# Ternary weight quantisation in the turned layout, with group sums from a matmul, inside a fused Perceiver layer

### What is the reference?

```python
def ternary_quant(w_fp32, g=64):
    w = w_fp32.astype(jnp.bfloat16)
    w_g = w.reshape(-1, g)
    scale = jnp.clip(jnp.mean(jnp.abs(w_g), axis=-1, keepdims=True), 1e-08, None)
    q = jnp.clip(jnp.round(w_g / scale), -1, 1)
    w_hat = (q * scale).reshape(w.shape)
    return w + jax.lax.stop_gradient(w_hat - w)

def ffn(x, w_gate_up, w_proj):            # (4096, 512), (512, 2048)
    gate, up = jnp.split(jnp.einsum('bsd,hd->bsh', x, ternary_quant(w_gate_up)), 2, axis=-1)
    return jnp.einsum('bsh,dh->bsd', rms_norm(silu(gate) * up), ternary_quant(w_proj))

x = x + cross_attention(layernorm(x), ctx, mask, ...)   # 16 heads of 128, 4 kv heads, 4096 context rows
x = x + differential_attention(layernorm(x), ...)
x = x + ffn(layernorm(x), w_gate_up, w_proj)
```

### Which lines change?

The host hands over each weight piece already turned, so that the 64 weights of a group lie along partitions. ScalarE's absolute values (the tile `tbig`) go to TensorE, where one matmul with a 128 x 128 block matrix of ones gives every element its group's sum in PSUM. VectorE scales that to a 128 x 512 tile and compares in one instruction with the limit folded in. The reduction, the two 128 x 8 operations, the four transposes of the finished piece and ScalarE's copy of it are gone; `tr` is stored directly, from two buffers. The stages' lags move.

```diff
-    ternary_lag = {"Qa": 2, "Qb": 6, "Qc": 7, "Qd": 8, "Qe": 11, "Qf": 13}
+    ternary_lag = {"Qa": 2, "Qb": 6, "Qc": 7, "Qd": 9, "Qe": 12, "Qf": 13}
...
@@ tensor
-                elif what == "Qf":
-                    pe.wait_ge(tr_done, i + 1)
-                    wait_free(v_free, trT_done, i + 1)
-                    for c in range(DC):
-                        last = nc.tensor.transpose(ps_v[:, :].bitcast(BF16)[:, c * P:(c + 1) * P],
-                                                   tr[:, c * P:(c + 1) * P], ident16[:, :])
-                    last.then_inc(trT_ps, 1)
+                elif what == "Qc":
+                    pe.wait_ge(tabsolute_done, i + 1)
+                    wait_free(v_free, tscale_done, i + 1)
+                    if i == 0:
+                        pe.wait_ge(blocks_done, 3)
+                    nc.tensor.matmul(ps_v[:, :], blocks[:, :], tbig[:, :], start=True, stop=True).then_inc(tsum_ps, 1)
@@ scalar (above it, unchanged: Qb waits for that_done of the piece before, then Abs into tbig, Sign into tsign)
-                elif what == "Qf":
-                    act.wait_ge(trT_ps, i + 1)
-                    if i >= 2:
-                        act.wait_ge(t_stored[i % 2], i // 2 * 16)
-                    nc.scalar.copy(trT[:, i % 2, :], ps_v[:, :].bitcast(BF16)[:, 0:BANK]).then_inc(trT_done, 1)
@@ vector
-                elif what == "Qb":
...
-                    nc.vector.tensor_reduce(tabs[:, :], grouped(tw16[:, i % 3, :]), AX.X, ALU.add,
-                                            apply_absolute_value=True).then_inc(tabs_done, 1)
...
-                    nc.vector.tensor_scalar(tscale[:, slot, :], tabs[:, :], 1.0 / QG, 1e-8, ALU.mult, ALU.max)\
+                elif what == "Qc":
+
+                    dve.wait_ge(tsum_ps, i + 1)
+                    if i >= 1:
+                        dve.wait_ge(tmag_done, i)
+                    nc.vector.tensor_scalar(tscale[:, :], ps_v[:, :], 1.0 / QG, 1e-8, ALU.mult, ALU.max)\
                       .then_inc(tscale_done, 1)
+                elif what == "Qd":
                     dve.wait_ge(tscale_done, i + 1)
-                    nc.vector.tensor_scalar(tlimit[:, :], tscale[:, slot, :], 257.0 / 512.0, None, ALU.mult)\
-                      .then_inc(tlimit_done, 1)
-                elif what == "Qc":
...
-                    nc.vector.tensor_tensor(grouped(tbig[:, :]), grouped(tbig[:, :]), over_group(tlimit[:, :]),
-                                            ALU.is_gt).then_inc(tbig_done, 1)
+                    nc.vector.scalar_tensor_tensor(tbig[:, :], tscale[:, :], 257.0 / 512.0, tbig[:, :], ALU.mult,
+                                                   ALU.is_lt).then_inc(tbig_done, 1)
                 elif what == "Qe":
                     dve.wait_ge(tdelta_done, i + 1)
-                    if i >= 1:
-                        dve.wait_ge(trT_ps, i)
-                    nc.vector.tensor_tensor(tr[:, :], tw16[:, i % 3, :], that[:, :], ALU.add).then_inc(tr_done, 1)
+                    if i >= 2:
+                        dve.wait_ge(t_stored[i % 2], i // 2 * 16)
+                    nc.vector.tensor_tensor(tr[:, i % 2, :], tw16[:, i % 3, :], that[:, :], ALU.add).then_inc(tr_done, 1)
@@ gpsimd (Qd; the products with the sign and the subtraction behind it are unchanged)
                     pool.wait_ge(tbig_done, i + 1)
                     if i >= 1:
                         pool.wait_ge(tr_done, i)
-                    nc.gpsimd.tensor_tensor(grouped(that[:, :]), grouped(tbig[:, :]),
-                                            over_group(tscale[:, slot, :]), ALU.mult).then_inc(tmag_done, 1)
+                    nc.gpsimd.tensor_tensor(that[:, :], tbig[:, :], tscale[:, :], ALU.mult).then_inc(tmag_done, 1)
@@ host
-        "ffn_w": np.concatenate([np.asarray(L0_ffn_w_gate_up).reshape(GU_PIECES, P, D), proj.reshape(-1, P, BANK)]),
+        "ffn_w": np.concatenate([np.asarray(L0_ffn_w_gate_up).reshape(GU_PIECES, P, D), proj.reshape(-1, P, BANK)])
+        .reshape(PIECES, P, DC, P).transpose(0, 3, 2, 1).reshape(PIECES, P, BANK),
```

More of the change, by code:

```diff
@@ L258, in cross_attention_stage @@
         tsign = m.sb("tsign", [P, BANK], BF16)
-        tabs = m.sb("tabs", [P, NG])
-        tscale = m.sb("tscale", [P, 2, NG], BF16)
-        tlimit = m.sb("tlimit", [P, NG])
+        tscale = m.sb("tscale", [P, BANK], BF16)
+        blocks = m.sb("blocks", [P, P], BF16)
         tbig = m.sb("tbig", [P, BANK], BF16)
         that = m.sb("that", [P, BANK], BF16)
-        tr = m.sb("tr", [P, BANK], BF16)
-        trT = m.sb("trT", [P, 2, BANK], BF16)
+        tr = m.sb("tr", [P, 2, BANK], BF16)
         ps_s = [m.ps(f"ps_s{i}") for i in range(2)]
@@ L371, in cross_attention_stage @@
         tabsolute_done = m.sem("tabsolute_done")
-        tabs_done = m.sem("tabs_done")
+        blocks_done = m.sem("blocks_done")
+        tsum_ps = m.sem("tsum_ps")
         tscale_done = m.sem("tscale_done")
-        tlimit_done = m.sem("tlimit_done")
         tbig_done = m.sem("tbig_done")
@@ L379, in cross_attention_stage @@
         tr_done = m.sem("tr_done")
-        trT_ps = m.sem("trT_ps")
-        trT_done = m.sem("trT_done")
         t_stored = [m.sem(f"t_stored{i}") for i in range(2)]
@@ L389, in over_heads @@
             return a.unsqueeze(2).to_broadcast([P, GROUP, HD])
[L391 to L395, removed]
         @block.sync
@@ L482, in _ @@
                 elif what == "Qf":
-                    sp.wait_ge(trT_done, i + 1)
-                    sp.dma_start(ternary_dram[i], trT[:, i % 2, :]).then_inc(t_stored[i % 2], 16)
+                    sp.wait_ge(tr_done, i + 1)
+                    sp.dma_start(ternary_dram[i], tr[:, i % 2, :]).then_inc(t_stored[i % 2], 16)
                 elif what == "P" and i % 2 == 1 and i + 1 < NH:
@@ L956, in _ @@
                                             ALU.subtract).then_inc(pT_lo_done, 1)
-                elif what == "Qb":
-                    slot = i % 2
-                    dve.wait_ge(tw16_done, i + 1)
-                    nc.vector.tensor_reduce(tabs[:, :], grouped(tw16[:, i % 3, :]), AX.X, ALU.add,
-                                            apply_absolute_value=True).then_inc(tabs_done, 1)
-                    dve.wait_ge(tabs_done, i + 1)
+                elif what == "Qc":
+                    dve.wait_ge(tsum_ps, i + 1)
                     if i >= 1:
                         dve.wait_ge(tmag_done, i)
-                    nc.vector.tensor_scalar(tscale[:, slot, :], tabs[:, :], 1.0 / QG, 1e-8, ALU.mult, ALU.max)\
+                    nc.vector.tensor_scalar(tscale[:, :], ps_v[:, :], 1.0 / QG, 1e-8, ALU.mult, ALU.max)\
                       .then_inc(tscale_done, 1)
+                elif what == "Qd":
                     dve.wait_ge(tscale_done, i + 1)
-                    nc.vector.tensor_scalar(tlimit[:, :], tscale[:, slot, :], 257.0 / 512.0, None, ALU.mult)\
-                      .then_inc(tlimit_done, 1)
-                elif what == "Qc":
-                    dve.wait_ge(tlimit_done, i + 1)
-                    dve.wait_ge(tabsolute_done, i + 1)
-                    nc.vector.tensor_tensor(grouped(tbig[:, :]), grouped(tbig[:, :]), over_group(tlimit[:, :]),
-                                            ALU.is_gt).then_inc(tbig_done, 1)
+                    nc.vector.scalar_tensor_tensor(tbig[:, :], tscale[:, :], 257.0 / 512.0, tbig[:, :], ALU.mult,
+                                                   ALU.is_lt).then_inc(tbig_done, 1)
                 elif what == "Qe":
                     dve.wait_ge(tdelta_done, i + 1)
-                    if i >= 1:
-                        dve.wait_ge(trT_ps, i)
-                    nc.vector.tensor_tensor(tr[:, :], tw16[:, i % 3, :], that[:, :], ALU.add).then_inc(tr_done, 1)
+                    if i >= 2:
+                        dve.wait_ge(t_stored[i % 2], i // 2 * 16)
+                    nc.vector.tensor_tensor(tr[:, i % 2, :], tw16[:, i % 3, :], that[:, :], ALU.add).then_inc(tr_done, 1)
                 elif what == "P":
@@ L1067, in _ @@
             nc.gpsimd.memset(max_old[:, :, :], HUGE).then_inc(init_done, 1)
+            nc.gpsimd.memset(blocks[:, :], 0.0).then_inc(blocks_done, 1)
+            pool.wait_ge(blocks_done, 1)
+            for half in range(2):
+                nc.gpsimd.memset(blocks[half * QG:(half + 1) * QG, half * QG:(half + 1) * QG], 1.0)\
+                  .then_inc(blocks_done, 1)
             pool.wait_ge(ready, 5)
+            pool.wait_ge(blocks_done, 3)
             for t in range(QT):
```

### Where does the old version spend its time?

The page is one execution under the profiler, slowest core; times in us unless marked ns, Lnnn a source line. Parts: engine busy times, 40 slices in busy tenths (PEclk is TensorE's granted clock), DMA queues, the critical chain, the costliest instruction groups (busy, mean ns, idle before and its releaser), DMA issues. The chain is left out here.

```text
span 930.9 us, 15226 instructions; the slowest of 8 cores (908.8 to 930.9 us)
## 1 busy us (share of the span) xinstructions
PE 867.8 (93%) x4964; PEld 684.4 (74%) x4964; DVE 680.7 (73%) x1608; ACT 514.0 (55%) x1064; POOL 382.9 (41%) x468
## 2 busy tenths in 40 slices
PE   5789999999999999999999999989999999999997
PEld 4568687777776777777777777767777777776785
DVE  5565689998775899997758999977588787552335
ACT  3354368777443787784427878744276666522312
POOL 2266115665661366657623656576231100100310
PEclk9899999999999999999999999999999999999589
DMA  9515122234120132331202322321012221302700
GB/s 254 175 57 203 35 67 70 74 93 141 35 63 29 63 97 63 97 120 62 63 12 71 95 74 81 107 92 40 23 57 74 92 68 46 121 17 66 252 2 7
DMA packets 41775, 75.87 MB, mean 81 GB/s; under 512 B 4512, under 2 KB 16800, under 8 KB 40544
## 3 DMA queue, kind: packets, MB, share of 16 engines
q1 hardware_dynamic: 41696, 74.89, 25.6%
HBM read 64.26 MB, written 10.62 MB: 80 GB/s over the span
## 5 line engine op out<-in xcount | busy, mean ns | idle before, releaser
L776 ACT CAST x_pT_hi<-x_ps_pT 128x512 fp32r<-128x512 f32 x256 | 149.6, 584 | 134.8 <-PE x_ps_oT L609 123.0
L584 PE MATMUL x_ps_s<-x_kT_hi,x_q 128*128 128x512 f32 x512 | 209.2, 414 | 13.1 <-DVE x_max_new L940 10.4
L955 DVE TENSOR_TENSOR x_pT_lo<-x_ps_pT,x_pT_hi 128x512 fp32r<-128x512 f32 x256 | 175.5, 687 | 47.3 <-ACT x_pT_hi L776 45.4
L597 PE MATMUL x_ps_pT<-all_ident,all_p 128*128 128x128 f32 x1024 | 153.8, 273 | 4.9 <-DVE x_pT_lo L955 4.9
L597 PEld LDWEIGHTS x_ps_pT<-all_ident,all_p 128*128 128x128 f32 x1024 | 126.2, 141 | 38.8 <-DVE x_pT_lo L955 8.5
L761 ACT ACTIVATE all_p<-all_p,x_max_new 128x1024 f32<-128x1024 f32 x128 | 147.6, 1153 | 5.9 <-DVE x_max_new L940 5.7
L584 PEld LDWEIGHTS x_ps_s<-x_kT_hi,x_q 128*128 128x128 f32 x512 | 96.1, 188 | 48.9 <-DVE x_max_new L940 14.5
L609 PE MATMUL x_ps_oT<-x_pT_hi,x_v_hi 128*128 128x512 f32 x256 | 121.5, 475 | 1.0 <-ACT x_oT L782 1.0
L940 DVE CUSTOM_DVE_ANT_0 all_p<-x_ps_s,all_mask,x_max_mid 128x512 f32<-128x512 f32 x128 | 94.6, 744 | 14.4 <-PE x_ps_s L584 14.0
L609 PE MATMUL x_ps_oT<-x_pT_lo,x_v_hi 128*128 128x512 f32 x256 | 101.2, 395 | 0.0
L609 PE MATMUL x_ps_oT<-x_pT_hi,x_v_lo 128*128 128x512 f32 x256 | 100.8, 394 | 0.0
(11 more groups left out here) (222 smaller groups left out, 1738.1 us busy)
## 6 DMA issues: line engine op xcount, KB each, us to landing
x_q<-q_dram SPq DMA_DIRECT2D x30, 512.0 KB, 3.5
all_tw<-in_ffn_w SPq DMA_DIRECT2D x48, 256.0 KB, 2.7
x_c_in<-in_context SPq DMA_DIRECT2D x32, 256.0 KB, 2.9
ternary_dram<-x_trT SPq DMA_DIRECT2D x48, 128.0 KB, 1.7
all_p<-in_Wq SPq DMA_DIRECT2D x4, 1024.0 KB, 19.4
q_dram<-x_q SPq DMA_DIRECT2D x8, 512.0 KB, 3.1
all_mask<-in_mask SPq DMA_DIRECT2D x8, 512.0 KB, 6.0
x_c_in<-in_Wo SPq DMA_DIRECT2D x8, 512.0 KB, 3.6
```

Of the source, the lines that this page charges most:

```text
L584: last = nc.tensor.matmul(ps_s[n % 2][:, :], q[:, unit % 2, a, r * P:(r + 1) * P], b[:, u // QT, c * BANK:(c + 1) * BANK], start=(k == 0), ...
L597: last = nc.tensor.transpose(ps_pT[n % 2][:, r * P:(r + 1) * P], p[:, u % 2, r, e * P:(e + 1) * P], ident[:, :])
L776: nc.scalar.copy(pT_hi[:, n % 2, :], ps_pT[n % 2][:, :]).then_inc(pT_hi_done, 1)
L955: nc.vector.tensor_tensor(pT_lo[:, n % 2, :], ps_pT[n % 2][:, :], f32(pT_hi[:, n % 2, :]), ALU.subtract).then_inc(pT_lo_done, 1)
```

### What were the times without the change?

| What | Value |
|---|---|
| Median of 3 runs | 933.09 us (930.53 to 936.33) |
| Span of the profiled execution | 930.9 us (slowest core; the cores 908.8 to 930.9) |
| Busy over the span: TensorE, VectorE, ScalarE, GpSimd | 93%, 73%, 55%, 41% |
| VectorE: reduction L962, scale L967, limit L970, compare L975, addition L982 | 674, 222, 172, 694, 482 ns, x48 each |
| VectorE: low part L955, score maximum L940 | 687 ns x256, 744 ns x256 |
| GpSimd: times scale L1144, times sign L1148, minus weight L1150, cast L1131 | 1064, 1173, 1208, 651 ns, x48 each |
| ScalarE: absolute L793, sign L794, copy of the turned piece L799 | 633, 619, 592 ns, x48 each |
| ScalarE: exponential L761, cast L776, copy L782 | 1153 ns x128, 584 ns x256, 577 ns x32 |
| TensorE: transpose of a piece L624 | 221 ns x192 (four a piece, overlapping) |
| ScalarE idle before L793, waiting for GpSimd L1148 | 10.5 us in all |

### Faster or slower?

Slower: a run takes 9.0% more time than it did.

The changed kernel took 1017.33 us (median of 4 runs, 1014.28 to 1021.38). Against the kernel before the ratio is 1.0903, with a 95% interval of 1.0860 to 1.0946: 9% slower. The direction was forecast; the predicted time was 978 us, with 1000 us as the upper end.

The account below looks back on a forecast made before the run. The prediction took a compare-to-compare wait loop through VectorE, GpSimd and ScalarE to bound steps without projections: 36 x 1.4 = 50 us lost, perhaps 5 us given back among projections, giving 978 us, between 950 and 1000.

Parts of the forecast that it names:

- The direction: Whole kernel: slower by over 1%, chance 0.88; within 1%, 0.05; faster by over 1%, 0.07.
- TensorE neither wins nor loses by the matmul itself: TensorE away from projections: four dropped transposes held it about 0.2 us; one 512-column matmul costs the same.
- VectorE saves 0.4 us a piece, ScalarE its copy: Away from projections: VectorE drops 0.67, 0.39, 0.69, gains two operations of 0.65 us each; ScalarE saves 0.59 us.
- The loop: Compare to compare, away from projections: VectorE 4.8, GpSimd 2.2, ScalarE 2.55 us; 9.6 us instead of 8.2.
- 36 pieces times 1.4 us make 50 us: Steps without projections: some 36 of 48 pieces each lose 1.4 us to the loop, 50 us in all.
- Among projections TensorE has work enough to hide it, and the lighter engines give back perhaps 5 us: Steps with projections: TensorE's work hides the loop, and lighter engines return perhaps 5 us.
- The other side named: Strongest opposing case: ScalarE's idle time absorbs its wait, VectorE keeps 0.4 us on 36 pieces; about 920 us.

### Why the direction was right and the size wrong

The changed kernel took 1017.3 us against 933.1. The main cause is a loop of waits between engines, closed by the new place of the compare; the new operations lengthen it but do not close it. VectorE's compare is issued at lag 9; GpSimd then needs 1.17 and 1.15 us for two products; ScalarE may overwrite the single tile of absolute values, and that of the signs, only after them; its turn is one step behind the compare, at lag 10; behind that stand its sign, an exponential or a copy, and the cast on which VectorE's next low part waits; and behind the low part VectorE has the scaling and two more steps to do before it comes to the next compare. ScalarE idled 128.2 us for GpSimd where it had idled 10.5. Runs from both sides show it: with two slots for the absolute values and the sign taken two steps later, all new operations kept, the kernel took 927.6 us, 0.995 of before; and with the old operations kept and only the compare and what follows it issued later, it took 990.6 us. In the steps without projections a piece took 8.26 us before, 9.57 with the old operations in the new places, and 10.30 in the changed kernel.

Point by point:

- **TensorE neither wins nor loses by the matmul itself: held, nearly.** The prediction put the four transposes at about 0.2 us, from their start at 342.68 to TensorE's next work. That next work starts at 343.04, so it was 0.36 us there; in the pieces it is about 0.21 and 0.36 in turn. Measured to the second score matmul behind them, where both kernels can be compared, it was 0.67 and 0.52 us with the transposes and 0.47 with the 512-column matmul: about 0.1 us won. With the loop gone the matmul had no idle time before it, and a piece took 7.86 us, against 8.26 before.
- **VectorE saves 0.4 us a piece, ScalarE its copy: held in busy time, but not everywhere on the way to the end.** VectorE's busy time fell by 15.9 us (0.33 a piece) and ScalarE's by 22.0. Scaling and compare were estimated at 0.65 us each and took 0.68. The addition, taken as unchanged, grew from 0.48 to 0.79 us on average.
- **The loop: held, mis-sized.** It was put at 9.6 us; in the steady pattern one compare follows the other after 9.47 and 11.02 us in turn, 10.24 on average. Two terms were too small. The addition was entered at 0.4 us: every second one lasts 1.30 us, starting while GpSimd adds two tiles of 32-bit numbers for 1.28 us and ending just behind it, which makes 0.45 us on average. GpSimd's two products were entered at 2.2 us, from their lengths before: from the start of the first (370.32) to the start of the absolute values (372.81) it is 2.49 us, which makes 0.3 us. ScalarE's part was entered 0.1 us too long. Together that is the missing 0.64 us. With the addition moved behind the compare all additions took 0.42 us and the steady distance was 10.0 us.
- **"36 pieces times 1.4 us make 50 us": too small.** The prediction took 36 pieces to pass in steps without projections. Counted in the traces there are 31 distances between pieces of this kind, each 2.04 us longer (10.30 against 8.26): 63 us. The count was too high and the price too low.
- **"Among projections TensorE has work enough to hide it, and the lighter engines give back perhaps 5 us": wrong, and the largest part of the miss.** The three stretches with projections became 24.2 us longer instead of 5 us shorter. In the first of them TensorE waited 5.3 us for absolute values and 2.6 us, before a value projection, for VectorE to read the sums out of the PSUM bank that both use; before the change neither wait was there, and the stretch grew by 7.7 us. The granted clock fell too: at 296, 486 and 732 us, once in each stretch, a window of 2 us shows 0.50 of full speed, where all windows of these stretches were at 1.00 before. Worked out from those windows and their neighbours, that is an estimated 1.7 us of TensorE's time each. In the kernel with two slots the loop is gone, and those stretches are still 12.9 us longer than before, while value projections wait 13.2 us for that bank and the clock falls four times. The prediction had no term for the bank, whose sums VectorE now has to empty, nor for the clock; how much each of them took is not shown, since no run changed the bank alone.
- **The other side named, ScalarE's wait absorbed and 920 us reached: it did not happen here.** ScalarE's wait reached VectorE and TensorE; with the wait removed by the two slots it was 927.6 us. The steps without projections then took 12.6 us less than before, near the 14 us of 0.4 us on 36 pieces, and those with projections took 12.9 us back.
- **A rival that the runs exclude:** that TensorE's own 80.6 us of waiting for the absolute values is the cost. With the sum one step later that wait was 0.2 us, and the kernel took about 1040 us, because ScalarE still stood 138.3 us and TensorE waited for work behind that instead (43.0 us for ScalarE's copy, 32.1 us for VectorE's low part). Why that kernel is some 20 us slower than the changed one, with a distance of 10.62 us against 10.30, was not traced to the end; from 200 to 800 us its granted clock was 0.96 on average where the changed kernel had 0.99, each on its slowest core.

### What carries over to other kernels?

When several engines walk one list in order and a tile has a single buffer, moving one stage changes the slack of every wait that frees the tile: follow it from the moved instruction around to itself, and compare that sum with the present distance between pieces. A stage that is off the critical path of one engine can hold the next piece's first stage, and all that this engine has queued behind it. Then ask who else uses the memory: a second slot (here 1 KB a partition), with the sign moved out of its way, was worth some 90 us, and waits for a shared PSUM bank still came to 13 us. A lag table is a change of its own; test it with the old operations before judging the new ones.

### What did the runs show of the hardware that was not expected?

- An addition of two 16-bit tiles of 128x512 on VectorE takes 0.41 us alone and 1.30 us when it starts 0.26 us into a 1.28 us addition on GpSimd; the compare of two SBUF tiles went from 0.68 to 1.24 us in the same way. With the compare issued late in the old kernel even the 128x8 scaling grew, from 222 to 704 ns on average: one lasted from 389.24 to 390.37 beside a GpSimd subtraction from 389.19 to 390.35:

```profile
389.19 1.16 POOL L1150 TENSOR_TENSOR x_that<-x_that,x_tw 128x512 bf16<-128x512 bf16 x1
...
389.24 1.13 DVE L967 TENSOR_SCALAR x_tscale<-x_tabs 128x8 bf16<-128x8 f32 x1
```

  Operations that read PSUM were not lengthened: of the 256 low parts of the changed kernel 59 lay for over 0.5 us beside a GpSimd operation on two tensors, and none took more than 0.69 us. The Trainium skill, "GPSIMD Engine Reference", section "Specifications", says that GpSimd's SBUF interfaces are shared with VectorE, with contention against VectorE instructions that have two SBUF inputs or run in a two-port mode; the addition and the compare here, with two SBUF inputs each, agree with it. The 128x8 scaling has one SBUF input, and no run here shows whether it ran in such a mode.

- With the addition one step later, a TensorE wait of 2.29 us was followed by matmuls at about half the full clock (0.56 and 0.58 granted in two windows of 2 us, near 1.2 of the 2.4 GHz) until about 369.6 us. The changed kernel has waits of 2.30 us as well, and its clock stayed at 1.00 through 360 to 440 us; among its projections the clock fell to 0.50 (296 to 298 us) behind waits of only 1.27 and 0.60 us. So the length of one wait alone does not decide it. The distances between pieces with such a stretch were about 1.7 us longer.
